# CoPE attention on eight cores: clamped places kept in SBUF, anchors turned inside the picks, one query order, ones added ahead of the eighth relu, inclusive sum first

### What is the reference?

```python
logits = jnp.einsum('bhqd,bhkd->bhqk', Q, K) / jnp.sqrt(jnp.asarray(d, Q.dtype))

def cope(query, attn_logits, pos_emb):
    npos_max = pos_emb.shape[-1]                      # 64
    gates = jax.nn.sigmoid(attn_logits)
    pos = jnp.flip(jnp.cumsum(jnp.flip(gates, axis=-1), axis=-1), axis=-1)
    pos = jnp.minimum(pos, npos_max - 1)
    pos_ceil = jnp.ceil(pos).astype(jnp.int32)
    pos_floor = jnp.floor(pos).astype(jnp.int32)
    logits_int = jnp.einsum('bhqd,dn->bhqn', query, pos_emb)
    logits_ceil = jnp.take_along_axis(logits_int, pos_ceil, axis=-1)
    logits_floor = jnp.take_along_axis(logits_int, pos_floor, axis=-1)
    w = pos - pos_floor
    return logits_ceil * w + logits_floor * (1.0 - w)

scores = jax.nn.softmax(logits + cope(Q, logits, pos_emb), axis=-1)
out = jnp.einsum('bhqk,bhkd->bhqd', scores, V)
```

### Which lines change?

The two matmuls of `places` change order: the inclusive sum (`upto`) is issued once four of the six links are done, the exclusive one (`before`) after all six. `near` writes the clamped places to an SBUF tile (`offset`) and no longer back to PSUM. The separate `anchor` tile and the operation that made it in another query order are gone: `rounded` itself is turned, ScalarE subtracts the rounding constant while it converts the anchors to bytes, and the table rows, the picks and everything behind them use the order `(l h)` of the queries instead. The turning moves from the start of TensorE's step t = 3 into the middle of the picks of the step before, and `keep_anchor` on ScalarE moves with it. The second half of `tables` moves to the start of step t = 3. `lift` comes ahead of the eighth relu in ScalarE's order. The tables are written with four DMAs to a quad rather than two, and their loads count on one semaphore for each buffer.

```diff
-        rounded, anchor = sb("c_rounded", [128, QUAD]), sb("c_anchor", [128, QUAD])
+        rounded, offset = sb("c_rounded", [128, QUAD]), sb("c_offset", [128, QUAD])
...
-        pick_ps = ps("c_pickps", [128, 4, 32, 16])
+        pick_ps = ps("c_pickps", [128, 16, 8, 16])
...
-            a = pick_ps[:, :, :, m]
+            a = pick_ps[:, :, :, m].rearrange("p h l -> p l h")
             if keys is None:
                 return a
-            return a.unsqueeze(1).to_broadcast([128, keys, 4, 32])
+            return a.unsqueeze(1).to_broadcast([128, keys, 8, 16])
 
         def split(a):
-            return a.rearrange("p k (b r) -> p k b r", r=32)
+            return a.rearrange("p k (l h) -> p k l h", l=8)
...
             def send_tables(i, s):
 
-                for n in range(2):
-                    sp.wait_ge(s_tablesb, 2 * i + n + 1)
-                    sp.dma_start(table_rows[s, 2 * n:2 * n + 2].rearrange("t q am -> q t am"), table_sb[n][:, :].rearrange("q (t am) -> q t am", t=2))\
-                        .then_inc(s_tablerows, 16)
+                for t in range(4):
+                    sp.wait_ge(s_tablesb, 2 * i + t // 2 + 1)
+                    sp.dma_start(table_rows[s, :, t], table_sb[t // 2][:, t % 2 * 256:(t % 2 + 1) * 256]).then_inc(s_tablerows, 16)
 
             def load_table(i, s):
 
                 after(sp, s_pickps, 4 * i - 4)
                 sp.sem_inc(s_tablefree, 1)
-                sp.wait_ge(s_tablerows, 32 * (i + 1))
-                src = table_rows[s].rearrange("t (h l) (a m) -> l a (t h) m", l=8, a=16)
+                sp.wait_ge(s_tablerows, 64 * (i + 1))
+                src = table_rows[s].rearrange("l t h (a m) -> l a (t h) m", a=16)
                 for l in range(8):
-                    sp.dma_start(table[s][l * 16:(l + 1) * 16, :, l, :], src[l, :, :, 0:WIDTH]).then_inc(s_tableload, 16)
+                    sp.dma_start(table[s][l * 16:(l + 1) * 16, :, l, :], src[l, :, :, 0:WIDTH]).then_inc(s_tableload[s], 16)
...
+                pe.wait_ge(s_chain, LINKS * i + 4)
+                nc.tensor.matmul(gate_ps[:, :], upto[:, :], place[s][:, 4, :], start=True, stop=False)
                 pe.wait_ge(s_chain, LINKS * (i + 1))
-                nc.tensor.matmul(gate_ps[:, :], before[:, :], place[s][:, 7, :], start=True, stop=False)
-                nc.tensor.matmul(gate_ps[:, :], upto[:, :], place[s][:, 4, :], start=False, stop=True).then_inc(s_placeps, 1)
+                nc.tensor.matmul(gate_ps[:, :], before[:, :], place[s][:, 7, :], start=False, stop=True).then_inc(s_placeps, 1)
 
             def turn_anchor(i):
 
-                pe.wait_ge(s_anchor, i + 1)
-                pe.wait_ge(s_edge, 4 * i + 8)
+                pe.wait_ge(s_edge, 4 * i + 7)
                 for t in range(4):
-                    mm = nc.tensor.transpose(gate_ps[:, t * QT:(t + 1) * QT], anchor[:, t * QT:(t + 1) * QT], ident[:, :])
+                    mm = nc.tensor.transpose(gate_ps[:, t * QT:(t + 1) * QT], rounded[:, t * QT:(t + 1) * QT], ident[:, :])
...
-            def pick(n, between):
+            def pick(n, between, turning=False):
 
                 i, s, t, x = where(n)
                 pe.wait_ge(s_hot, n + 1)
                 if t == 0:
-                    pe.wait_ge(s_tableload, 128 * (i + 1))
+                    pe.wait_ge(s_tableload[s], 128 * (i // 2 + 1))
                 after(pe, s_prod, PRODUCTS * n - 1)
                 for h in range(16):
+                    if h == 8 and turning:
+                        turn_anchor(n // 4 + 1)
                     if h == 12:
                         between()
                     if h == 8:
                         after(pe, s_prod, PRODUCTS * n)
-                    r = h % 4
-                    mm = nc.tensor.matmul(pick_ps[:, h // 4, r * 8:(r + 1) * 8, 0:WIDTH], hot[t % 2][:, h, :],
+                    mm = nc.tensor.matmul(pick_ps[:, h, :, 0:WIDTH], hot[t % 2][:, h, :],
...
-                if t == 3 and more:
-                    turn_anchor(i + 1)
                 if live(n - 2):
                     shift(n - 2)
-                if t == 2 and most:
-                    tables(i + 2, 0)
+                if t > 1 and most:
+                    tables(i + 2, t - 2)
                 for at in range(4):
                     if t < 2 and more:
                         gates(i + 1, 4 * t + at)
@@ -1236,8 +1234,6 @@
                         (logits, add_start, add_middle)[at](n - 1)
                     if t == 2 and at == 0 and more:
                         places(i + 1, 1 - s, 2 * i + 5 if most else None)
-                if t == 3 and most:
-                    tables(i + 2, 1)
                 if live(n - 1):
                     add_rest(n - 1)
 
@@ -1246,7 +1242,7 @@
                         turn_peak(n - 1)
 
                 if live(n + 1):
-                    pick(n + 1, between)
+                    pick(n + 1, between, t == 2 and more)
...
-                nc.scalar.activation(anchor_rows[:, :], gate_ps[:, :], ACT.Copy).then_inc(s_anchorsb, 1)
+                nc.scalar.activation(anchor_rows[:, :], gate_ps[:, :], ACT.Identity, bias=eights[:, 0:1]).then_inc(s_anchorsb, 1)
...
-                if t == 3 and more:
-                    keep_anchor(i + 1)
                 if live(n - 2):
                     expo(n - 2)
                 if t < 2 and more:
                     for at in range(4):
                         gate(i + 1, 1 - s, 4 * t + at)
+                        if at == 3:
+                            lift(i + 1, 1 - s, t)
                         past(n + 1, PAST_AT[at])
                 if t > 1 and most:
                     keep_table(i + 2, t - 2)
                 if live(n + 1) and not (t < 2 and more):
                     past(n + 1, range(MIDDLE))
                     past(n + 1, (MIDDLE,))
-                if t < 2 and more:
-                    lift(i + 1, 1 - s, t)
+                if t == 2 and more:
+                    keep_anchor(i + 1)
...
             def near(i):
 
                 dve.wait_ge(s_placeps, i + 1)
-                nc.vector.tensor_scalar(gate_ps[:, :], gate_ps[:, :], 2.0 * NPOS + 6.0, -4.0, ALU.min, ALU.add).then_inc(s_edge, 1)
+                nc.vector.tensor_scalar(offset[:, :], gate_ps[:, :], 2.0 * NPOS + 6.0, -4.0, ALU.min, ALU.add).then_inc(s_edge, 1)
                 dve.wait_ge(s_edge, 4 * i + 6)
                 after(dve, s_anchorps, i)
-                nc.vector.tensor_scalar(rounded[:, :], gate_ps[:, :], 2.0 * NPOS - 6.0, EIGHTS, ALU.min, ALU.add).then_inc(s_edge, 1)
+                nc.vector.tensor_scalar(rounded[:, :], offset[:, :], 2.0 * NPOS - 6.0, EIGHTS, ALU.min, ALU.add).then_inc(s_edge, 1)
+
+            def near_rest(i, s):
+
                 dve.wait_ge(s_edge, 4 * i + 7)
-                nc.vector.tensor_scalar(anchor[:, :].rearrange("p (t l h) -> p t h l", t=4, l=8),
-                                        rounded[:, :].rearrange("p (t h l) -> p t h l", t=4, l=8), EIGHTS, None, ALU.subtract).then_inc(s_anchor, 1)
-
-            def near_rest(i, s):
-
-                dve.wait_ge(s_anchor, i + 1)
-                nc.vector.scalar_tensor_tensor(out=rounded[:, :], in0=rounded[:, :], scalar=EIGHTS, in1=gate_ps[:, :],
+                nc.vector.scalar_tensor_tensor(out=offset[:, :], in0=rounded[:, :], scalar=EIGHTS, in1=offset[:, :],
                                                op0=ALU.subtract, op1=ALU.subtract).then_inc(s_edge, 1)
                 dve.wait_ge(s_edge, 4 * i + 8)
-                nc.vector.tensor_scalar(upper[s][:, :], rounded[:, :], 0.0, None, ALU.is_le).then_inc(s_edge, 1)
+                nc.vector.tensor_scalar(upper[s][:, :], offset[:, :], 0.0, None, ALU.is_le).then_inc(s_edge, 1)
                 dve.wait_ge(s_edge, 4 * i + 9)
-                nc.vector.scalar_tensor_tensor(out=place[s][:, 4, :], in0=upper[s][:, :], scalar=-4.0, in1=rounded[:, :],
+                nc.vector.scalar_tensor_tensor(out=place[s][:, 4, :], in0=upper[s][:, :], scalar=-4.0, in1=offset[:, :],
                                                op0=ALU.mult, op1=ALU.subtract).then_inc(s_near, 1)
...
-                far = upper[s][:, t * QT:(t + 1) * QT].bitcast(U32).rearrange("p (b r) -> p b r", r=32)
+                far = upper[s][:, t * QT:(t + 1) * QT].bitcast(U32).rearrange("p (l h) -> p l h", l=8)
+                both = pick_ps[:, :, :, :].rearrange("p h l m -> p l h m")
                 for at, width in ((0, 2), (4, 8)):
-                    ins = nc.vector.copy_predicated(pick_ps[:, :, :, at:at + width], far.unsqueeze(3).to_broadcast([128, 4, 32, width]),
-                                                    pick_ps[:, :, :, at + 2:at + 2 + width])
+                    ins = nc.vector.copy_predicated(both[:, :, :, at:at + width], far.unsqueeze(3).to_broadcast([128, 8, 16, width]),
+                                                    both[:, :, :, at + 2:at + 2 + width])
...
-                        for blocks in (slice(0, 2), slice(2, 4)):
```

(32 more changed lines are left out.)

### Where does the old version spend its time?

The page is one execution under the profiler, slowest core; times in us unless marked ns, Lnnn a source line. Parts: engine busy times, 40 slices in busy tenths (PEclk is TensorE's granted clock), DMA queues, the critical chain, the costliest instruction groups (busy, mean ns, idle before and its releaser), DMA issues. The chain is left out here.

```text
span 2619.4 us, 35737 instructions; the slowest of 8 cores (2605.1 to 2619.4 us)
## 1 busy us (share of the span) xinstructions
PE 2305.0 (88%) x12144; PEld 1648.0 (63%) x12144; DVE 1803.8 (69%) x3146; ACT 1206.6 (46%) x2046; POOL 1505.8 (57%) x1323
## 2 busy tenths in 40 slices
PE   7785999996935999999999999999999999999864
PEld 3563545553623777777777777777777777777621
DVE  2334444552434888888888888888888888888544
ACT  0241333332124566556655665665566556655210
POOL 0002334320014788878878887888788788878322
PEclk9896999998967999999999999999999999999876
DMA  7432121112412232222322222322223222222051
GB/s 194 97 88 89 56 58 50 56 43 63 117 48 51 47 70 50 48 63 57 55 48 62 60 51 44 74 50 50 62 56 57 48 61 62 51 44 54 3 151 60
DMA packets 491651, 166.98 MB, mean 64 GB/s; under 512 B 417730, under 2 KB 447170, under 8 KB 491470
## 3 DMA queue, kind: packets, MB, share of 16 engines
q1 hardware_dynamic: 473038, 162.60, 26.8%
q10 hardware_dynamic: 18432, 2.11, 0.5%
HBM read 117.14 MB, written 47.45 MB: 63 GB/s over the span
## 5 line engine op out<-in xcount | busy, mean ns | idle before, releaser
L1552 POOL TENSOR_TENSOR c_total<-c_total,c_over 128x384 f32<-128x384 f32 (+3 forms) x896 | 830.3, 927 | 179.1 <-DVE c_over L1455 67.4
L1302 ACT ACTIVATE c_over<-c_place,c_thresholds 128x384 f32<-128x384 f32 (+4 forms) x1024 | 553.5, 607 | 192.0 <-PE c_scoreps L1182 170.7
L1155 PEld LDWEIGHTS c_pickps<-c_table,c_hot 128*128 128x128 f32 x4096 | 490.1, 194 | 113.3 <-issue 67.6
L1155 PE MATMUL c_pickps<-c_table,c_hot 128*128 128x112 f32 x4096 | 497.8, 277 | 40.5 <-DVE c_hot L1421 19.9
L1542 POOL TENSOR_TENSOR c_place<-c_place 128x1024 f32<-128x1024 f32 (+1 forms) x128 | 267.7, 2112 | 150.3 <-DVE c_place L1415 150.3
L1455 DVE TENSOR_TENSOR c_over<-c_over,c_pickps 128x384 f32<-128x384 f32 (+3 forms) x896 | 341.5, 453 | 0.0
L1532 POOL TENSOR_TENSOR c_place<-c_place 128x512 f32<-128x512 f32 x192 | 245.5, 1279 | 49.7 <-ACT c_place L1285 31.0
L1430 DVE COPY_PREDICATED c_pickps<-c_upper,c_pickps 128x256 f32<-128x256 uint32 (+1 forms) x256 | 199.8, 826 | 93.0 <-PE c_pickps L1155 93.0
L694 POOL CAST a_q<-a_q 128x1024 fp32r<-128x1024 f32 x15 | 15.6, 1042 | 430.9 <-DMA a_k<-t_ka 397.6
L676 ACT ACTIVATE a_probs<-a_turnedps 128x1024 f32<-128x1024 f32 x128 | 131.1, 1024 | 283.6 <-PE a_turnedps L570 283.6
L1217 PEld LDWEIGHTS c_softps<-c_v,c_probs 128*128 128x128 f32 x2048 | 248.7, 193 | 9.8 <-issue 1.4
(11 more groups left out here) (213 smaller groups left out, 3344.0 us busy)
## 6 DMA issues: line engine op xcount, KB each, us to landing
c_digits<-t_digits SPq DMA_DIRECT2D x128, 256.0 KB
t_tables<-c_tablesb SPq DMA_DIRECT2D x64, 256.0 KB, 4.2
c_table<-t_tables SPq DMA_DIRECT2D x256, 56.0 KB, 6.2
a_q<-t_qa SPq DMA_DIRECT2D x16, 512.0 KB
a_k<-t_ka SPq DMA_DIRECT2D x16, 512.0 KB
c_q<-t_qb SPq DMA_DIRECT2D x64, 128.0 KB
c_k<-t_kb SPq DMA_DIRECT2D x32, 256.0 KB
t_kb<-m_out SPq DMA_DIRECT2D x16, 256.0 KB, 3.8
```

What stands on the lines that cost most here:

```text
L1155: mm = nc.tensor.matmul(pick_ps[:, h // 4, r * 8:(r + 1) * 8, 0:WIDTH], hot[t % 2][:, h, :], table[s][:, t * 16 + h, :, :], start=True, st ...
L1302: nc.scalar.activation(over[x][:, at:at + keys, :], place[s][:, key:key + keys, t * QT:(t + 1) * QT], ACT.Relu, scale=sign, bias=threshold ...
L1552: nc.gpsimd.tensor_tensor(a, a, b, ALU.add).then_inc(s_add, 1)
```

### How fast was the old version?

| | before |
|---|---|
| time, median of 3 | 2622.64 us (2621.26 to 2710.87) |
| profiled execution: time, span | 2621.11 us, 2619.4 us |
| span of the eight cores | 2605.1 to 2619.4 us |
| busy: PE, DVE, POOL, ACT | 2305.0 (88%), 1803.8 (69%), 1505.8 (57%), 1206.6 (46%) us |
| mean granted TensorE clock | 0.926 |
| stretch 900 to 2395 us (CoPE): PE, DVE, POOL busy | 1438.96, 1298.82, 1213.52 of 1495 us |

### What was predicted before the run?

The CoPE loop, about 51.2 us a quad with TensorE busy nearly throughout, was the bound. Saving 2.25 us less 0.4 is net 1.9 for 31 quads, 59 us, rounded to 60: 2622.6 - 60 gives 2562 us, range 2532 to 2604.

### What happened to the run time?

Change in run time: -2.9%.

The changed kernel takes 2545.07 us (median of 4 runs, 2542.24 to 2642.89) against 2621.95 us for the kernel before beside it: a ratio of 0.9705, 95% interval [0.9686, 0.9724]. (The highest value of each kernel is a run in which one die had a lower clock; the ratio leaves such runs out.) The profiled execution has a span of 2542.3 us; the eight cores lie between 2530.7 and 2542.3 us. That is 77.1 us less than the span of before.

The account below looks back on a forecast made before the run.

Parts of the forecast that it names:

- The clock holds: TensorE behind the wait before `places`: with about 0.35 us idle left of 1.28, the clock stays at 2.4 GHz, not 1.2.
- one wait of 0.41 us without slower matmuls behind it: TensorE's wait for the one-hot matrix, 0.41 us, given as the ground for expecting the clock to hold.
- Work leaves the path behind the last link: `places`: the inclusive sum's 0.94 us moves into the wait; 4.28 us shrink to 0.94 + 1.09, saving 2.25 with the clock.
- net gain of 1.9 us a quad: CoPE loop: saving of 2.25 us less 0.4 us for the turned anchors, for each of 31 quads, 59 us.
- The turned anchors cost: Turning now before the pick's end: 0.60 us with about 0.36 exposed, charged as 0.4 us a quad.
- Late digits: Digit loads in the CoPE stage that now start sooner: may save a few us more, left out of the sum.
- The rival on the slow side: VectorE reading picks with wider stride: 1.8 us longer a tile, quad grows 4.7 us, about 2710 us; slower 0.05.
- The earlier `lift` and the lighter `near`: ScalarE's `lift` ahead and VectorE's lighter `near` in the CoPE loop: worth little, as GpSimd's links stay on the loop.

### Why was the prediction right, and which of its sizes were off?

The prediction gave 2562 us with a range of 2532 to 2604, and faster by over 2% as the likeliest outcome; the time was 2545.07 us, ratio 0.9705. **The main cause of the gain is that the inclusive sum now runs inside TensorE's wait for GpSimd's links.** With that edit alone the kernel before took 2547.53 us, ratio 0.9706; with everything but that edit it took 2638.41 us, 0.7% slower than before.

**The clock holds.** The prediction said that behind the 1.28 us wait TensorE ran at 0.50 of its clock, the 1.2 GHz level, and that a wait of about 0.35 us would leave it at 2.4 GHz. Both were so: the wait is now 0.29 us and the stretch behind it shows 1.00. The ground that it gave, one wait of 0.41 us without slower matmuls behind it, was thin: no size of wait from which the clock falls was known, and the length alone turned out not to decide (see the last section). The clock is the larger part of the gain. When the wait was filled with a matmul whose result is thrown away, and all the real work stayed where it was, the kernel took 2567.89 us (ratio 0.9786), and a regular quad 49.6 us against 51.2: 1.6 us by the clock. The Trainium skill describes a related case in "TensorE: Matmul & The Clock Gate", section "A second HAM failure mode: psum-queue depth-cycling": frequent idle moments between groups of matmuls make the clock swing between its half and its full rate, and the throughput suffers by what is paid between bursts. The trace agrees that short idle moments can bring the swing. It differs in that they need not be frequent, as taking 1 us off a single wait in each quad ended it, and in where the cost shows: the two passes of the sum behind the wait took 2.04 us together instead of 1.12.

**Work leaves the path behind the last link.** The prediction let the inclusive sum's 0.94 us count as moved. The regular quad is 48.75 us with the real sum ahead against 49.6 with the thrown-away one, 0.85 us. Clock and moved work together were put at 2.25 us; the regular quad fell by 2.45 (51.2 to 48.75), so this term was 0.2 us too small, 6 us in all. The stretch that the prediction measured, from the exclusive sum to the relu's matmuls, gives 4.28 - 1.89 = 2.39 of it; the prediction expected 0.94 + 1.09 = 2.03 us to be left there where 1.89 were measured. (Its net gain of 1.9 us a quad was 2.25 - 0.4 = 1.85 rounded up: unrounded, 31 quads give 57 us and not 60.)

**The turned anchors cost.** The prediction charged 0.4 us a quad, since the transposes moved from a spot where TensorE waited for VectorE's compare to one ahead of the pick's end. Right: the wait for the one-hot matrix grew from 0.41 to 0.84 us, and with the turning put back in the changed kernel a regular quad fell from 49.17 to 48.76 us.

**Late digits were left out of the sum, and that was the larger miss.** The prediction reckoned with regular quads of 51.2 us, while the mean was 51.55, so 31 × 0.35 = 11 us were never in it. Nine times, in eight of the quads above the regular length, VectorE had waited for a digit load, 5.3 us in all, and TensorE behind it. In the changed kernel, where the anchors are turned earlier, none of the eight cores has such a wait, and the mean is within 0.03 us of the regular quad. It is the early turning that removes them, with what moved along with it (the copy of the anchors to bytes and the second half of the tables): with these put back, every core has 3 or more of these waits again, and with the sums' order put back but the turning left early no core has one. The prediction had said that late loads might save a few us more, and left them out. With regular quads 2.03 us shorter (63 us) and the 10 us of the irregular ones, 73 of the 77 us of the profiled spans are accounted for; the last 4 lie outside the thirty quads measured. The worst such quad (54.58 us), in the timelines of TensorE and of VectorE in the kernel before:

```profile
1126.00 4.08 PE L1155 MATMUL c_pickps<-c_table,c_hot 128*128 128x112 f32 x24 [2.27 <-DVE c_hot L1421]
```

```profile
1124.66 1.29 DVE L1421 TENSOR_SCALAR c_hot<-c_digits,c_digit 128x2048 f32<-128x2048 uint8 x1 [1.85 <-DMA c_digits<-t_digits]
```

The load came 1.85 us late, TensorE idled 2.27 us, and the picks behind took 4.08 us instead of 2.93, because here too the clock fell (0.51 from 1128 to 1131 us).

**The two halves of the early turning partly cancel.** It costs 0.41 us in a regular quad and saves late digits: on the slowest core the mean with the turning put back is 48.91 us against 49.20, some 9 us in all in favour of the later place. The times, 2542.16 and 2545.07 us with overlapping intervals, don't settle that.

**What did not matter.** The rival on the slow side was that the wider stride with which VectorE now reads the picks would cost 1.8 us a tile. A mux's two copies take 1.56 us as before, the product with 512 elements 677 ns against 682, the one with 1024 elements 1209 against 1210. The earlier `lift` and the lighter `near` were said to be worth little. The changed kernel with the turning put back differs in these parts, in the query order and in the table DMAs from the kernel before with the sum's order alone, and their regular quads are 48.76 and 48.75 us. So these parts together are worth nothing in a regular quad; they weren't tried one by one.

### What carries over to other kernels?

Price a short wait of TensorE by what runs behind it, not by its own length: here a wait of 1.28 us cost 1.6 us more through the slow matmuls behind it. If part of the work behind the wait depends on something older, put it ahead; if nothing does, even useless work in the gap can pay (a matmul whose result was thrown away made this kernel 2.1% faster). And take a loop's length as a mean over all its turns: the typical turn hid 11 us, most of it from late loads.

### What did the runs show of the hardware that was not expected?

**The same wait does not always bring the fall, nor the same fall.** In the kernel before, one quad had a wait of 1.33 us and ran on at full clock. Its TensorE timeline, and the clock of three whole quads (length, busy, clock, DMA share, GB/s):

```profile
1054.47 1.10 PE L1131 MATMUL c_gateps<-c_place,c_before 128*128 128x512 f32 x2 [1.33 <-POOL c_place L1532]
1055.40 1.02 PE L1132 MATMUL c_gateps<-c_place,c_upto 128*128 128x512 f32 x2
```

```profile
1054.47:1104.13 49.66, 47.95 (x300) 1.00 0.31 56
1104.13:1158.71 54.58, 51.06 (x301) 0.94 0.24 54
1520.36:1571.57 51.21, 49.54 (x301) 0.97 0.24 58
```

The quad without the fall is 49.66 us, the length of a regular quad once the wait was filled (49.6). Waits for the one-hot matrix of 0.84 us in every quad of the changed kernel, and of 1.01 and even 2.16 us in single quads of before, left the picks behind them at 2.93 us; behind one of 2.27 us they took 4.08. With the sums put back in the changed kernel, quads of about 51.7 us were followed by one of 53.0 after every third or so. So the length of a wait alone doesn't decide; what does was not settled.

**A VectorE operation out of SBUF took turns with GpSimd.** The second clamp of `near` used to read PSUM at 0.69 us and now reads SBUF. Its row of the kernel before, then two rows of the kernel after (shortest, median, longest ns):

```profile
L1402 DVE TENSOR_SCALAR c_rounded<-c_gateps x29: 691/691/693, 903.3 to 2347.3; 128x512 f32<-128x512 f32 x29
```

```profile
L1398 DVE TENSOR_SCALAR c_rounded<-c_offset x30: 426/694/729, 901.9 to 2328.7; 128x512 f32<-128x512 f32 x30
L1406 DVE TENSOR_SCALAR c_upper<-c_offset x30: 426/427/427, 905.9 to 2332.7; 128x512 f32<-128x512 f32 x30
```

The last row is an operation of the same shape that runs while GpSimd waits for its successor, and always takes 427 ns. The clamp runs with GpSimd's `gather_up` under way in all thirty quads. It takes 0.67 to 0.73 us in 17 of them and 0.43 to 0.45 us in 13, and where it is fast, GpSimd's row of additions is mostly slow. Two quads of the changed kernel, in the timelines of VectorE and of GpSimd:

```profile
1541.37 0.73 DVE L1398 TENSOR_SCALAR c_rounded<-c_offset 128x512 f32<-128x512 f32 x1
...
1590.52 0.43 DVE L1398 TENSOR_SCALAR c_rounded<-c_offset 128x512 f32<-128x512 f32 x1
```

```profile
1537.92 6.50 POOL L1546 TENSOR_TENSOR c_total<-c_total,c_over 128x512 f32<-128x512 f32 x7
...
1587.08 6.79 POOL L1546 TENSOR_TENSOR c_total<-c_total,c_over 128x512 f32<-128x512 f32 x7
```

In ten of the 13 quads with the fast clamp the seven additions take 6.78 to 6.80 us; in the 17 others they never take more than 6.52. So one of the two loses about 0.3 us, now this one and now that. The Trainium skill, "SBUF — State Buffer", section "Who interferes with whom", states that VectorE in its two-port modes contends with GpSimd for a shared pair of ports, and that the one that issues first holds the pair while the other is blocked. These rows agree with that picture; no run here shows in which mode the clamp ran.
